# Decoder layer on eight cores: head loads in chunks, residual in the head, first norm's factor in the context softmax, epsilon in the aggregation

### What does this kernel compute?

```python
x = _layernorm(x + _L0_attn_ref(x, L0_attn_wq, L0_attn_wkv, L0_attn_wo), axis=-1)
x = _layernorm(x + _L0_xattn_ref(x, ctx_4096, L0_xattn_Wq, L0_xattn_bq, L0_xattn_Wk, L0_xattn_bk), axis=-1)
x = _layernorm(x + _L0_ffn_ref(x, L0_ffn_w_gate, ...), axis=-1)
# x: (4, 256, 512) f32, ctx_4096: (4, 1601, 512) f32
# _layernorm: (x - mean) / sqrt(var + 1e-5)
# attn: 32 heads of 128, causal softmax(q k^T * 192**-0.5) v, then wo
# xattn: Q = x Wq^T + bq; K = ctx Wk^T + bk; softmax(Q K^T * 512**-0.5) ctx
# ffn: dynamic int8-like quantisation of x; silu(gate) * up, clipped, quantised again; down
```

### Which lines change?

The x columns and the first pair's key weights come as four loads of 256 KB, chunk c holding slice c of both; each chunk is multiplied for both heads as it lands, and the residual is added into `o_bank` there, from x's columns against the identity, instead of from `x_own` (a load that is dropped) near the last pair. The identity is loaded from ScalarE's queue at the start. Twelve dummy matmuls at the start become eight, and the eight between the first pair's matmuls are gone. In the first norm x1 is only centred; 1/std goes, with the softmax scale, into `srow`, which scales the scores, their maximum and `cb`, the bias bq being multiplied by std (spread over all rows by a matmul of ones with a diagonal); x1 is multiplied by 1/std later. The query copies with their bias move from ScalarE to VectorE. Epsilon becomes a third entry of `bn_aggr`'s input in all three norms. Two FFN scalings go ahead of `cb`; both transposes of `up` go ahead of the gate's projection; the second half of the output is stored from ScalarE's queue.

```diff
@@ loads
-            half = PIECE // 2
-            k_raw, k_dram = raw_of(("k", 0)), source(("k", 0))
-            sp.dma_start(x_f[:, 0:half], x_cols[:, 0:half]).then_inc(x_front_in, 16)
-            sp.dma_start(k_raw[:, 0:half], k_dram[:, 0:half]).then_inc(first_k_in, 16)
-            sp.dma_start(x_f[:, half:PIECE], x_cols[:, half:PIECE]).then_inc(x_back_in, 16)
-            sp.dma_start(k_raw[:, half:PIECE], k_dram[:, half:PIECE]).then_inc(landed[INDEX[("k", 0)]], 16)
+            for c in range(DC):
+                sp.dma_start(first[:, c, :], first_in[:, 2 * S * c:2 * S * (c + 1)]).then_inc(chunk_in[c], 16)
...
-                if n == INDEX[("q", 1)]:
-                    sp.dma_start(ident[:, :], ident_in).then_inc(ident_set, 16)
...
-                    sp.dma_start(x_own[:, :], x_rows).then_inc(own_in, 16)
@@ stores
-            for j in range(2):
-                half = slice(j * D // 2, (j + 1) * D // 2)
-                sp.wait_ge(y_done, j + 1)
-                sp.dma_start(out[:, half], y[:, half]).then_inc(stored, 16)
+            sp.wait_ge(y_done, 1)
+            sp.dma_start(out[:, 0:D // 2], y[:, 0:D // 2]).then_inc(stored, 16)
...
+            act.wait_ge(y_done, 2)
+            act.dma_start(out[:, D // 2:D], y[:, D // 2:D]).then_inc(stored, 16)
@@ gpsimd
-                pool.tensor_tensor(rstd, var, minus_half, ALU.pow).then_inc(rstd_done, 1)
+                pool.tensor_tensor(rstd, mv[:, 1:2], minus_half, ALU.pow).then_inc(rstd_done, 1)
...
             deviation(1)
+            pool.tensor_tensor(std, mv[:, 1:2], plus_half, ALU.pow).then_inc(std_done, 1)
@@ scalar
+            act.dma_start(ident[:, :], ident_in).then_inc(ident_set, 16)
             act.wait_ge(warm_set, 1)
...
-            act.wait_ge(consts_in, 32)
-            for c in range(DC):
-                act.wait_ge(xq_mm, c + 1)
-                nc.scalar.activation(qt[:, c, :], q_bank[c][:, 0:P], ACT.Identity, bias=bq[:, c:c + 1])\
-                    .then_inc(xq_out, 1)
+            act.wait_ge(std_mm, 1)
+            nc.scalar.copy(std_rows[:, :], std_bank[:, 0:P]).then_inc(std_out, 1)
...
-                                     bias=xbias[:, g:g + 1], scale=XSCALE,
+                                     bias=xbias[:, g:g + 1], scale=srow,
@@ vector
+            def set_epsilon(n_parts):
+
+                nc.vector.memset(stats[:, 6 * n_parts + 2:6 * n_parts + 3], D * EPS).then_inc(epsilon_set, 1)
...
-                ch.step(nc.vector.bn_aggr(mv, stats[:, 0:6 * n_parts]))
-                ch.settle()
-                nc.vector.tensor_scalar(var, mv[:, 1:2], EPS, None, ALU.add).then_inc(var_done, 1)
+                nc.vector.bn_aggr(mv, stats[:, 0:6 * n_parts + 3]).then_inc(var_done, 1)
...
             part_stats(0, o_bank[:, :])
-            moments(1)
+            ch.settle()
+            nc.vector.bn_aggr(mv, stats[:, 0:9]).then_inc(var_done, 1)
+            norms[0] += 1
+            dve.wait_ge(var_done, norms[0])
             for half in HALF_ROW:
-                scaled(x1[:, half], o_bank[:, half]).then_inc(x1_done, 1)
+                nc.vector.tensor_scalar(x1[:, half], o_bank[:, half], mv[:, 0:1], None, ALU.subtract)\
+                    .then_inc(x1_done, 1)
+            dve.wait_ge(std_done, 1)
+            nc.vector.tensor_scalar(x2[:, 0:P], ident[:, :], std, None, ALU.mult).then_inc(std_diagonal, 1)
+            dve.wait_ge(rstd_done, norms[0])
+            ch.step(nc.vector.tensor_scalar(srow, rstd, XSCALE, None, ALU.mult))
...
-            for j in range(3, ROW_PIECES):
+            low(("rows", 3))
+            low(("rows", 4))
+            dve.wait_ge(consts_in, 32)
+            dve.wait_ge(std_out, 1)
+            for c in range(DC):
+                dve.wait_ge(xq_mm, c + 1)
+                nc.vector.scalar_tensor_tensor(qt[:, c, :], std_rows[:, :], bq[:, c:c + 1], q_bank[c][:, 0:P], ALU.mult,
+                                               ALU.add).then_inc(xq_out, 1)
+            for j in range(5, ROW_PIECES):
                 low(("rows", j))
+            ch.step(nc.vector.memset(stats, 0.0))
+            ch.settle()
+            set_epsilon(2)
...
-            dve.wait_ge(cb_mm, 1)
-            ch.step(nc.vector.tensor_scalar(cb, cb_bank[:, 0:1], XSCALE, None, ALU.mult))
             dve.wait_ge(ffn_rows_in, 16)
             scale_ffn(0)
             scale_ffn(1)
+            dve.wait_ge(cb_mm, 1)
+            ch.step(nc.vector.tensor_scalar(cb, cb_bank[:, 0:1], srow, None, ALU.mult))
...
             xp_low(3)
+            ch.step(nc.vector.tensor_scalar(x1[:, :], x1[:, :], rstd, None, ALU.mult))
@@ tensor
+                def residual(c):
+                    nc.tensor.matmul(o_bank[:, c * P:(c + 1) * P], x_f4[:, c, P:2 * P], ident[:, :],
+                                     start=c == 0, stop=False)
+
+                for c in range(DC):
+                    pe.wait_ge(chunk_in[c], 16)
+                    for h in range(2):
+                        nc.tensor.matmul(qk_bank[h][:, P:3 * P], first_k[:, c, h * P:(h + 1) * P], x_f4[:, c, :],
                                          start=c == 0, stop=c == DC - 1)
-                keep_clock(2)
+                    if c == 1:
+                        pe.wait_ge(ident_set, 16)
+                        residual(0)
+                    if c > 0:
+                        residual(c)
...
-            keep_clock(12)
+            keep_clock(8)
             first_pair()
...
             output_head(PAIRS - 2, 0)
-            pe.wait_ge(own_in, 16)
-            nc.tensor.matmul(o_bank[:, :], ident[:, :], x_own[:, :], start=False, stop=False)
             transpose_p(PAIRS - 1)
...
+                    if name == "xq" and j == 1:
+                        pe.wait_ge(std_diagonal, 1)
+                        nc.tensor.matmul(std_bank[:, 0:P], ones[:, :], x2[:, 0:P], start=True, stop=True)\
+                            .then_inc(std_mm, 1)
...
-            transpose_quantised(1, 0, quant_up, up_t_bank, up_t_mm)
-            project_quantised(0, 0, gate_out)
-            transpose_quantised(1, 1, quant_up, up_t_bank, up_t_mm)
-            project_quantised(0, 1, gate_out)
+            for j in range(2):
+                transpose_quantised(1, j, quant_up, up_t_bank, up_t_mm)
+            for j in range(2):
+                project_quantised(0, j, gate_out)
```

More of the change, by code:

```diff
@@ L49, in stream_order @@
 def stream_order():
-    by_turn = [[("k", 0), ("q", 0), ("v", 0)]]
+    by_turn = [[("q", 0), ("v", 0)]]
     for p in range(PAIRS):
@@ L70, in whole @@
 def whole(k):
-    return k in (("k", 0), ("q", 0), ("xq", 0), ("xq", 1), ("xk", 0), ("xk", 1))
+    return k in (("q", 0), ("xq", 0), ("xq", 1), ("xk", 0), ("xk", 1))
 def high_engine(k):
@@ L105, in settle, with build @@
         self.engine.wait_ge(self.semaphore, self.n)
-def build(nc, x_cols, x_rows, mask_in, w_stream, ctx_cols, ctx_rows, xa_bq, xa_bk, ffn_rows, ident_in, out):
+def build(nc, first_in, mask_in, w_stream, ctx_cols, ctx_rows, xa_bq, xa_bk, ffn_rows, ident_in, out):
     ctx = ExitStack()
@@ L122, in build @@
         cols_lo = sb("cols_lo", [P, cols_w], F32R)
-        x_f = sb("x_f", [P, PIECE], F32)
+        first = sb("first", [P, DC, 2 * S], F32)
         xt = sb("xt", [P, 2, PIECE], F32R)
@@ L132, in build @@
         ident = sb("ident", [P, P], F32)
-        x_own = sb("x_own", [P, D], F32)
         x1 = sb("x1", [P, D], F32)
@@ L140, in build @@
         small = sb("small", [P, 128], F32)
+        ones = sb("ones", [P, P], F32)
+        std_rows = sb("std_rows", [P, P], F32)
         zeros = sb("zeros", [P, 512], BF16)
@@ L157, in build @@
         neg_magic, magic = small[:, 34:35], small[:, 38:39]
-        stats = small[:, 40:52]
+        stats = small[:, 80:95]
         mv = small[:, 52:54]
-        rstd, minus_half, var = small[:, 54:55], small[:, 55:56], small[:, 68:69]
+        rstd, minus_half = small[:, 54:55], small[:, 55:56]
+        std, plus_half, srow = small[:, 96:97], small[:, 97:98], small[:, 98:99]
         qsc = small[:, 56:68]
-        x_f4 = x_f[:, :].rearrange("p (c t) -> p c t", c=DC)
+        x_f4, first_k = first[:, :, 0:S], first[:, :, S:2 * S]
         xt4 = xt[:, :, :].rearrange("p h (c t) -> p h c t", c=DC)
@@ L191, in build @@
         cb_bank = bank[3]
+        std_bank = bank[4]
         xs_bank = [bank[1], bank[2], bank[5], bank[7]]
@@ L202, in build @@
         mask_here = sem("mask_here")
-        x_front_in = sem("x_front_in")
-        x_back_in = sem("x_back_in")
-        first_k_in = sem("first_k_in")
+        chunk_in = [sem(f"chunk_in{c}") for c in range(DC)]
         ident_set = sem("ident_in")
@@ L210, in build @@
         half_set = sem("half_set")
+        stats_clear = sem("stats_clear")
+        epsilon_set = sem("epsilon_set")
         var_done = sem("var_done")
         rstd_done = sem("rstd_done")
-        own_in = sem("own_in")
+        std_done = sem("std_done")
+        std_diagonal = sem("std_diagonal")
+        std_mm = sem("std_mm")
```

(59 more changed lines are left out.)

### What does the profiler show before the change?

The page is one execution under the profiler, slowest core; times in us unless marked ns, Lnnn a source line. Parts: engine busy times, 40 slices in busy tenths (PEclk is TensorE's granted clock), DMA queues, the critical chain, the costliest instruction groups (busy, mean ns, idle before and its releaser), DMA issues.

```text
span 234.5 us, 4288 instructions; the slowest of 8 cores (232.1 to 234.5 us)
## 1 busy us (share of the span) xinstructions
PE 223.7 (95%) x1657; PEld 204.4 (87%) x1657; DVE 162.1 (69%) x334; ACT 142.9 (61%) x268; POOL 18.5 (8%) x15
## 2 busy tenths in 40 slices
PE   7699999999999999999999999999999999999980
PEld 2489999999999999999999999999997599888550
DVE  0239995958769596968667594949485645887754
ACT  2159995857767685858666775858574722562310
POOL 0000000041221404040000000000000000000300
PEclk9999999999999999999999999999999999999996
DMA  5999999969796999999797848575665181000001
GB/s 85 347 310 281 298 349 321 257 210 231 221 266 231 274 252 225 297 334 298 242 248 231 279 147 239 132 258 173 188 182 145 78 198 73 1 0 4 0 0 45
DMA packets 13844, 46.62 MB, mean 199 GB/s; under 512 B 1792, under 2 KB 2432, under 8 KB 13696
## 3 DMA queue, kind: packets, MB, share of 16 engines
q1 hardware_dynamic: 13824, 46.35, 66.2%
HBM read 46.08 MB, written 0.26 MB: 198 GB/s over the span
## 4 chain that ended last, share of the span: by engine, by line
PE 85%; issue 5%; DVE 3%; DMA 3%; POOL 1%; ACT 0%; POOLq 0%; SPq 0%; DVEq 0%
PE bank L821 65%; PE bank L829 8%; PE bank L1015 3%; PE bank L922 3%; DMA raw<-w_stream 3%; PE bank L877 2%; PE bank L860 1%; DVE raw L682 1%; PE bank L835 1%; PE bank L959 1%; PE bank L1045 1%; POOL raw L394 1%; DVE small L658 0%; POOL small L385 0%; DVE raw L654 0%
## 5 line engine op out<-in xcount | busy, mean ns | idle before, releaser
L566 DVE TENSOR_TENSOR w_lo<-raw,w_hi 128x1024 fp32r<-128x1024 f32 (+1 forms) x69 | 82.3, 1214 | 7.0 <-ACT w_hi L403 5.5
L821 PE MATMUL bank<-w_hi,xt 128*128 128x256 f32 (+1 forms) x408 | 80.4, 287 | 0.0
L403 ACT CAST w_hi<-raw 128x1024 fp32r<-128x1024 f32 (+1 forms) x69 | 70.6, 1051 | 3.1 <-DMA raw<-w_stream 3.1
L821 PEld LDWEIGHTS bank<-w_hi,xt 128*128 128x128 f32 x408 | 65.3, 189 | 0.5
L821 PE MATMUL bank<-w_lo,xt 128*128 128x256 f32 (+1 forms) x204 | 57.7, 283 | 0.0
L821 PE MATMUL bank<-xt,w_hi 128*128 128x256 f32 x240 | 44.7, 284 | 0.0
L821 PEld LDWEIGHTS bank<-xt,w_hi 128*128 128x128 f32 x240 | 37.5, 188 | 1.3
L821 PEld LDWEIGHTS bank<-w_lo,xt 128*128 128x128 f32 x204 | 38.5, 189 | 0.2
L821 PE MATMUL bank<-xt,w_lo 128*128 128x256 f32 x120 | 33.6, 280 | 0.0
L595 DVE TENSOR_TENSOR at<-bank,at 128x256 fp32r<-128x256 f32 x15 | 6.4, 424 | 35.3 <-ACT at L430 35.3
L409 ACT ACTIVATE prob<-bank,small 128x256 f32<-128x256 f32 x32 | 14.9, 471 | 13.2 <-DVE small L576 13.2
(11 more groups left out here) (123 smaller groups left out, 271.0 us busy)
## 6 DMA issues: line engine op xcount, KB each, us to landing
raw<-w_stream SPq DMA_DIRECT2D x70, 512.0 KB, 7.1
raw<-ctx_cols SPq DMA_DIRECT2D x6, 512.0 KB, 7.9
raw<-ctx_rows SPq DMA_DIRECT2D x6, 512.0 KB, 5.5
rows<-ffn_rows SPq DMA_DIRECT2D x1, 1152.0 KB, 11.7
x_f<-x_cols SPq DMA_DIRECT2D x2, 256.0 KB, 5.9
raw<-w_stream SPq DMA_DIRECT2D x2, 256.0 KB, 7.0
x_own<-x_rows SPq DMA_DIRECT2D x1, 256.0 KB, 7.2
raw<-ctx_rows SPq DMA_DIRECT2D x1, 256.0 KB, 4.5
```

The lines of the kernel that those rows point to most:

```text
L403: nc.scalar.copy(parts(k)[0], raw_of(k)).then_inc(hi_done["act"], 1)
L566: nc.vector.tensor_tensor(lo, raw_of(k), hi.bitcast(F32), ALU.subtract).then_inc(lo_done["dve"], 1)
L821: ins = nc.tensor.matmul(out_, lhs(a, st), rhs(b, st), start=start and k == 0, stop=stop and k == n - 1)
```

### How long did it take before?

| what | value |
|---|---|
| time, median of 3 runs | 237.71 us (236.51 to 267.35) |
| time of the profiled execution | 236.26 us |
| its span (slowest core) | 234.5 us (cores 232.1 to 234.5) |
| granted clock of the cores | 0.992 to 0.998 |
| busy: PE, PEld, DVE, ACT, POOL | 223.7, 204.4, 162.1, 142.9, 18.5 us |
| chain that ended last, by engine | PE 85%, issue 5%, DVE 3%, DMA 3%, POOL 1% |
| moved by DMA | 46.62 MB, mean 199 GB/s |

### Did it help?

About level: a run takes 0.49% less time than it did.

The changed kernel takes 236.18 us (median of 20 runs, 235.48 to 237.08) against 237.74 us; the ratio is 0.9951 (0.9930 to 0.9973), so it is faster by half a per cent, 1.2 us. The forecast was a gain of 4.3 us, to 232.8 us.

A forecast was written before the change was run, and what follows sets the result against it. TensorE was taken to bound the kernel; head 2.2, residual 0.85, first norm 0.1, context softmax 0.5, norms 2 and 3 0.45, FFN order and store 0.2 sum to 4.3 us off about 237.1: 232.8 us, range 231.0 to 235.3.

The forecast's parts named there:

- TensorE bounds the kernel, and time falls only where its queue shortens or its gaps close: Whole kernel: TensorE is busy for 95% of the span and carries 85% of the chain of waits.
- The head, 2.2 us earlier: Kernel start to q0: eight dummies (1.7 us) dropped, key projection starting about 2 us sooner, DMA as floor; gain 2.2 us.
- The strongest way to the other side, TensorE's clock left at half speed, about 239 us: Head: sixteen first-pair matmuls take 0.86 instead of 0.43 us, head ends some 4 us later than before; no separate chance given.
- Residual, 0.85 us off the chain and hidden in DMA waits: The 0.86 us at 178.72 leaves the chain; its four pieces go into the head's DMA waits; gain 0.85 us.
- First norm, 0.1 us: Path to x1 loses two small operations and GpSimd's power, but ten dummies (2.15 us) still hold the transposes; gain 0.1 us.
- Context softmax, 0.5 us: First maximum no longer waits behind the scalings, now ahead of cb; TensorE's gap of 0.49 us closes; gain 0.5 us.
- Norms 2 and 3, FFN order and second store, 0.65 us: Norms 2 and 3: addition and hand-over gone, 0.23 us each, 0.45 us; FFN order and second store's queue: 0.2 us.
- the terms behind the head: Forecast gains: residual 0.85, first norm 0.1, context softmax 0.5, norms 2 and 3 0.45, FFN order and store 0.2 us.

### Why was the prediction wrong?

The main cause of the small gain: with fewer dummy matmuls and the key work cut into four bursts that wait for loads, TensorE runs much of the first pair at 1.2 GHz on some cores, and the slowest of eight cores is the time. On the slowest core of the profiled execution the first pair's query transposes start at 19.04 us instead of 16.66. With 20 dummy matmuls instead of 8 at the start, and nothing else changed, they start at 16.3 us at the latest and the time is 234.0 instead of 236.2 us (three runs against twenty, not timed side by side, with no overlap). Over all 20 runs of the changed kernel, 58 of the 160 core records have a mean clock of 0.990 or less, at least one in every run. With the twelve and the eight dummies put back it is 1 of 80, with twenty at the start 0 of 24, in the kernel before 28 of 240 (16 of 200 without its five slowest undisturbed runs). This count is a rough one: in the profiled execution of the changed kernel only cores 1 and 5 are in it, while six cores ran key matmuls at or near half speed.

- *TensorE bounds the kernel, and time falls only where its queue shortens or its gaps close.* Right where it could be read: the 2.0 us gained behind the head are a shorter queue (the residual, 0.8 us) and shorter waits of TensorE.
- *The head, 2.2 us earlier.* Wrong, and it is the step that failed: the head ended 2.4 us later on the slowest core. The forecast counted eight dummies of 0.215 us as removed cost, the key matmuls as free to follow their chunks at 0.43 us, and the landing of the weights behind the chunks as the only limit. On the core that set the time the second chunk came at 9.20 us after 2.54 us of idling, the granted clock was 0.50, and six key matmuls and the residual, 3.4 us at full speed, took 6.4, until 15.59. So the clock cost about 3.0 us there. Without that the head would have ended at about 16.1 us (an estimate: 19.04 less 3.0), 0.6 earlier than before and not 2.2, because the second chunk came so late; the run with 20 dummies fits this, with its latest head at 16.27 us. The two best cores, whose key matmuls ran at full speed, ended their heads at 13.76 and 13.88 us, 1.3 and 0.6 us earlier than the same cores before, and they do not set the time.
- *The strongest way to the other side, TensorE's clock left at half speed, about 239 us.* This was the mechanism that came, though not with that size: the kernel did not get slower. It was pictured as one state for all sixteen matmuls of the head, costing 4 us; in fact it strikes single cores and parts of the head (the granted clock of the slowest core was 0.50 from about 8.1 to 14.5 us), and the forecast took nothing off the head's 2.2 us for it. A sign of it was in the trace of before: its cores 5 and 7 needed 5.30 us for the twelve dummies, half speed to the last one, and on core 7 the first two key matmuls still took 1.45 us instead of 1.03, so there was nothing to spare.
- *Residual, 0.85 us off the chain and hidden in DMA waits.* Half right. It left the last pair (0.8 us less between the head's end and the last output projection on the two profiled cores; 0.67 us between the kernel with the old head and the changed one, medians). It is not hidden: on a late core all of it, 0.86 us at full speed, stands behind the second chunk in a queue with no gaps, so on that core it was moved and not saved.
- *First norm, 0.1 us.* The dummies do hold the transposes, as forecast. From the end of the last output projection to the first query matmul of the context attention it was 3.46 us and is 2.94, and the row of context matmuls behind it grew by 0.22 us for the added one: 0.3 us.
- *Context softmax, 0.5 us.* Right: from the first context scores to the first transposes 7.95 us before, 7.50 after.
- *Norms 2 and 3, FFN order and second store, 0.65 us.* From the first context transposes to GpSimd's multiplication by the quantisation's factors, behind the second norm, 0.37 us less, and 0.36 less from there to the end: 0.73 us, not divided further.

What the terms behind the head promised together came, 2.0 us of 2.1 (medians of the cores), but 0.8 of it is the residual, which the head then paid. Timeline of core 5 after, context softmax and norms (before: a wait of 0.49 us at 202.10, and an addition between the aggregation and GpSimd's power):

```profile
196.22 2.35 DVE L690 TENSOR_TENSOR raw<-raw,rows 128x1024 f32<-128x1024 f32 x2
...
198.61 0.22 DVE L715 TENSOR_SCALAR small<-bank,small 128x1 f32<-128x1 f32 x1
198.75 0.55 DVE L719 TENSOR_REDUCE small<-bank 128x1 f32<-128x384 f32 x1
...
202.93 0.55 PE L1067 MATMUL bank<-ident,xs 128*128 128x128 f32 x3
```

```profile
217.04 0.22 DVE L664 BATCH_NORM_AGGREGATE small<-small 128x2 f32<-128x15 f32 x1
217.34 0.55 POOL L378 TENSOR_TENSOR small<-small 128x1 f32<-128x1 f32 x1 [29.96 <-DVE small L664]
```

The transposes at 202.93 start 0.04 us after the matmul ahead of them, since the scalings (196.22) are over before the key bias arrives (198.61) and the first maximum follows at once. GpSimd starts 0.30 us after the aggregation's start; before it was 0.47.

With the head of the kernel before (its loads, dummies, first pair and residual) and only the parts behind it changed the kernel took 235.5 us (nine undisturbed runs, ratio 0.9941, 0.9903 to 0.9980): the parts behind the head account for the whole gain of the change within the noise. Open: how much of the head could still be had with a settled clock and earlier chunks, since no load order but the two was tried; and what decides on which core, and behind which wait, the clock falls.

### What carries over to other kernels?

A dummy matmul in a wait is no cost to be cut by its duration: ask of each what TensorE would do without it, and on which core. Read the head of all cores, not of the slowest alone, since the slowest of eight draws makes the time and the profile shows only one of them. Where loads land anywhere within 3 us, keep TensorE busy without a break up to the latest usual landing: one block of 20 dummies ahead of the first wait did better here (234.0 us) than twelve there and eight or four between the waits (235.1 and 235.9 us). With three runs of the first, timed apart from the others, this is likely and not shown beyond doubt.

### What did the runs show of the hardware?

- The clock comes up at a different moment on each core: the first twelve dummies of the kernel before took 4.28 us on core 0, 4.89 on core 4 and 5.30 on cores 5 and 7, and eight were enough for core 0 of the changed kernel and not for core 4, at nearly the same idle time behind them (1.14 and 1.12 us).
- A similar idle time can be harmless or not: behind twelve dummies and one pair of key matmuls, core 1 came back at full speed from an idle time of 2.16 us between its chunks, core 5 at half speed from 1.72 us (the changed kernel with twelve dummies at the start). In the old head core 4 came back at full speed from 1.87 us in one execution and at half speed from 2.12 us in another.
- The granted clock of a stretch can read 1.00 while matmuls run at half speed: on core 4 of the changed kernel it did at 6 to 8 us, where key matmuls took 0.89 us instead of 0.43.
- Neighbouring cores do not get their loads alike. In the changed kernel ScalarE took up v0, the sixth large load, at 11.30 and 13.26 us on cores 0 and 1, 11.05 and 12.94 on cores 2 and 3, 10.89 and 13.07 on cores 4 and 5, 12.62 and 10.80 on cores 6 and 7: one of each pair is 1.8 to 2.2 us ahead. With twenty dummies at the start it is 2.1, 1.6 and 1.5 us in three of the pairs and 0.1 in the fourth (cores 2 and 3, both late); with the loads of the kernel before 0.5 to 1.3 us. The Trainium skill, "HBM Reference", section "Specifications (TRN2)", says that the two cores of a pair share the bandwidth of one memory domain. This grouping is in keeping with it, by the 1.8 to 2.2 us, though no run here took one core of a pair away, so the cause is not shown.
